# Graph attention, second layer: PSUM sums of one sign read by one instruction over four banks

## The edit

The reduction of one sign of a unit becomes one instruction over all four banks (`sum_parts`), and it waits for the last matmul of that sign. Only the negative sums of the last unit are taken by two instructions, three banks and then one. The semaphores go with it: TensorE signals the end of its sweep, as it did, and no longer each bank but in the last unit, and it waits once for a sign's reduction, not four times.

```diff
--- before.py
+++ after.py
@@ -186,7 +186,7 @@
         mx1, mx1_ps, arg1, bd_ready = sem("mx1"), sem("mx1_ps"), sem("arg1"), sem("bd_ready")
         v_f32, v_hi, v_rest, v_mid, v_ready = sem("v_f32"), sem("v_hi"), sem("v_rest"), sem("v_mid"), sem("v_ready")
         signs, own_signs, masks, negs = sem("signs"), sem("own_signs"), sem("masks"), sem("negs")
-        pos_done, group_done, bank_done, reduced = sem("pos_done"), sem("group_done"), sem("bank_done"), sem("reduced")
+        pos_done, group_done, banks_done, reduced = sem("pos_done"), sem("group_done"), sem("banks_done"), sem("reduced")
         h_summed, h_mean_ps, h_mean_set = sem("h_summed"), sem("h_mean_ps"), sem("h_mean_set")
         combine_step = sem("combine_step")
         x1_in = [sem(f"x1_in{s}") for s in range(2)]
@@ -632,16 +632,16 @@
 
                 for i in range(HT):
                     b = i // BANK_TILES
-                    if g == 0 and i % BANK_TILES == 0 and not (isinstance(u, int) and u == 0):
-                        pe.wait_ge(reduced, u * (2 * BANKS) + (k * BANKS + b + 1 - 2 * BANKS))
+                    if g == 0 and i == 0 and u:
+                        pe.wait_ge(reduced, 2 * u + k - 1)
                         pe.nop(nofuse=True)
                     for j in range(GT):
                         at = i % BANK_TILES * 3 * HW
                         ins = pe.matmul(ps[:, BANKS * k + b, at:at + 3 * HW], slots[g % SLOTS][:, i, j, :].bitcast(FP8),
                                         V[:, g * GT + j, k, :], start=(g == 0 and j == 0 and i % BANK_TILES == 0),
                                         stop=(g == GROUPS - 1 and j == GT - 1), skip_group_check=True)
-                    if g == GROUPS - 1 and i % BANK_TILES == BANK_TILES - 1 and i < HT - 1:
-                        ins.then_inc(bank_done, 1)
+                    if u == UNITS - 1 and k == 1 and g == GROUPS - 1 and i == HT - BANK_TILES - 1:
+                        ins.then_inc(banks_done, 1)
                 ins.then_inc(done, 1)
 
             def positive(u, g):
@@ -916,19 +916,25 @@
                 dve.wait_ge(v_mid, h * VBATCHES + (b + 1))
                 dve.tensor_tensor(v_part(b, 2), work[:, b % 2], v_part(b, 1), ALU.subtract).then_inc(v_ready, 1)
 
+            def sum_parts(k, first, end):
+
+                return dve.tensor_reduce(R[:, k, first * BANK_TILES:end * BANK_TILES].rearrange("p (b t) c -> p b t c", t=BANK_TILES),
+                                         ps[:, BANKS * k + first:BANKS * k + end, 0:BANK_TILES * 3 * HW]
+                                         .rearrange("p b (t s c) -> p b t c s", t=BANK_TILES, s=3), X_AXIS, ALU.add)
+
             def reduce_banks(h, c, k):
 
                 u = h * HALVES + c
                 if k == 0 and not (isinstance(u, int) and u == 0):
                     dve.wait_ge(combine_step, u * COMBINE_STEPS)
-                for b in range(BANKS):
-                    if b < BANKS - 1:
-                        dve.wait_ge(bank_done, u * (2 * BANKS - 2) + (k * (BANKS - 1) + b + 1))
-                    else:
-                        dve.wait_ge(group_done if k else pos_done, u * GROUPS + GROUPS)
-                    dve.tensor_reduce(R[:, k, b * BANK_TILES:(b + 1) * BANK_TILES],
-                                      ps[:, BANKS * k + b, 0:BANK_TILES * 3 * HW].rearrange("p (t k c) -> p t c k", t=BANK_TILES, k=3),
-                                      X_AXIS, ALU.add).then_inc(reduced, 1)
+                if isinstance(u, int) and u == UNITS - 1 and k == 1:
+                    dve.wait_ge(banks_done, 1)
+                    sum_parts(k, 0, BANKS - 1)
+                    dve.wait_ge(group_done, u * GROUPS + GROUPS)
+                    sum_parts(k, BANKS - 1, BANKS).then_inc(reduced, 1)
+                else:
+                    dve.wait_ge(group_done if k else pos_done, u * GROUPS + GROUPS)
+                    sum_parts(k, 0, BANKS).then_inc(reduced, 1)
 
             def combine(h, c, step):
 
@@ -939,7 +945,7 @@
                 if step:
                     dve.wait_ge(combine_step, u * COMBINE_STEPS + step)
                 else:
-                    dve.wait_ge(reduced, u * (2 * BANKS) + 2 * BANKS)
+                    dve.wait_ge(reduced, 2 * u + 2)
                 if step == 0:
                     for k in range(2):
                         ins = dve.tensor_tensor(R[:, k], R[:, k], AC[:, k, rows, hs].to_broadcast([P, HT, HW]), ALU.mult)
```

## What the kernel has to compute

```python
h = (x @ W).reshape(N, H, D)                      # N = 4096, H = 4, D = 32
si = jnp.einsum('nhd,d->nh', h, a1)
sj = jnp.einsum('nhd,d->nh', h, a2)
e = si[:, :, None] + sj.T[None, :, :]
e = jnp.where(e > 0, e, ALPHA * e)
e = jnp.where(adj[:, None, :] > 0, e, NEG_INF)
attn = jax.nn.softmax(e, axis=-1)
out = jnp.einsum('nhm,mhd->nhd', attn, h).reshape(N, H * D)
# then layer norm with gamma and beta, and x is added
```

## Baseline

| what | value |
|---|---|
| median of 3 runs | 691.12 us (687.49 to 691.31) |
| profiled execution | 689.46 us |
| its span | 687.6 us |
| VectorE busy | 603.2 us, 88% of the span |
| TensorE matmuls busy | 584.0 us, 85% |
| ScalarE busy | 515.8 us, 75% |
| reductions of the second layer (L929) | 64, together 34.0 us |
| share of the matmuls of L640 in the chain that ended last | 20% of the span |

### Its profile

One profiled execution on the slowest core, in us unless ns is written; L12 is line 12 of the kernel. 1 busy time (PEld: TensorE's weight loads), 2 busy tenths in 40 slices (PEclk: granted clock), 3 DMA queues, 4 the chain that ended last, 5 costly groups with the idle time before them and its releaser, 6 DMA issues.

```text
span 687.6 us, 22846 instructions
## 1 busy us (share of the span) xinstructions
PE 584.0 (85%) x9440; PEld 499.6 (73%) x9440; DVE 603.2 (88%) x1058; ACT 515.8 (75%) x502; POOL 53.4 (8%) x107
## 2 busy tenths in 40 slices
PE   2769899999998927999988989988999989999900
PEld 2635555655665517998988989988999989999900
DVE  5899878787777657889999999999999999999965
ACT  3564435444443369999999998999999999999514
POOL 0001323122332210000000000000000000000000
PEclk9999999999999957999999999999999999999955
DMA  7983898998999511010020030020020120100032
GB/s 278 389 341 128 321 334 305 342 333 295 346 330 344 153 39 33 4 45 22 3 63 3 3 63 4 3 63 3 3 64 3 26 40 2 33 3 3 3 122 92
DMA packets 44111, 85.69 MB, mean 125 GB/s; under 512 B 3456, under 2 KB 25088, under 8 KB 44032
## 3 DMA queue, kind: packets, MB, share of 16 engines
q1 hardware_dynamic: 38704, 82.13, 35.1%
q10 hardware_dynamic: 5328, 2.36, 1.2%
HBM read 80.22 MB, written 4.26 MB: 123 GB/s over the span
## 4 chain that ended last, share of the span: by engine, by line
DVE 32%; PE 23%; DMA 20%; issue 13%; ACT 8%; DVEq 3%; ACTq 0%; SPq 0%
PE ps L640 20%; DMA arena<-in_adj 15%; ACT arena L400 6%; DVE arena L868 6%; DVE arena L968 5%; DVE mask L696 4%; DVE arena L975 2%; DVE arena L945 1%; DVE arena L929 1%; DMA mask<-in_b_fc 1%; DMA arena<-si_rows 1%; DVE mask L701 1%; PE ps L587 1%; DVE arena L908 1%; DMA out_rows<-late 1%
## 5 line engine op out<-in xcount | busy, mean ns | idle before, releaser
L640 PE MATMUL ps<-arena 128*128 128x99 bf16 x8192 | 372.4, 208 | 27.1 <-DVE arena L968 19.4
L640 PEld LDWEIGHTS ps<-arena 128*128 128x128 fp8e4 x8192 | 368.7, 97 | 30.9 <-issue 30.5
L400 ACT ACTIVATE arena<-arena,sj 128x2048 int8<-128x2048 f32 x192 | 366.5, 1988 | 7.5 <-PE ps L640 5.7
L587 PE MATMUL ps<-arena 128*128 128x388 bf16 x1024 | 178.7, 327 | 5.5 <-DVE arena L790 5.5
L968 DVE SCALAR_TENSOR_TENSOR arena<-arena,mask 128x2048 uint32<-128x2048 uint32 x64 | 146.2, 2284 | 8.3 <-ACT arena L400 8.3
L587 PEld LDWEIGHTS ps<-arena 128*128 128x128 fp8e4 x1024 | 100.0, 98 | 68.6 <-issue 6.3
L696 DVE TENSOR_SCALAR mask<-arena 128x1024 int32 (+1 forms) x108 | 76.9, 714 | 19.3 <-DMA arena<-in_adj 16.6
L868 DVE TENSOR_SCALAR arena<-arena 128x2048 int8<-128x2048 f32 x64 | 81.3, 1270 | 0.1
L975 DVE TENSOR_SCALAR arena<-arena 128x2048 uint32<-128x2048 uint32 x64 | 78.1, 1220 | 0.0
L351 ACT ACTIVATE arena<-mask 128x2048 int16 (+1 forms) x32 | 61.1, 1909 | 10.1 <-PE ps L587 4.0
L415 ACT ACTIVATE mv<-mv,eps 128x1 f32<-128x1 f32 x31 | 9.1, 295 | 75.9 <-DVE mv L818 75.9
(11 more groups left out here) (110 smaller groups left out, 351.7 us busy)
## 6 DMA issues: line engine op xcount, KB each, us to landing
arena<-in_adj SPq DMA_DIRECT2D x108, 512.0 KB, 5.1
mask<-in_adj SPq DMA_DIRECT2D x5, 2048.0 KB, 21.4
arena<-si_rows SPq DMA_DIRECT2D x8, 1024.0 KB, 9.2
hfeat<-in_x SPq DMA_DIRECT2D x4, 512.0 KB, 5.8
x_rows<-arena ACTq DMA_DIRECT2D x32, 64.0 KB, 4.2
late<-x_rows SPq DMA_DIRECT2D x6, 256.0 KB, 2.9
out_rows<-late SPq DMA_DIRECT2D x6, 256.0 KB, 3.2
arena<-x_rows SPq DMA_DIRECT2D x2, 256.0 KB, 3.7
```

The costliest lines, as they stand in the source:

```text
L400: act.activation(slots[g % SLOTS][:, :, j, :].bitcast(I8), sib[c].rearrange("p (t i) -> p t i", t=HT), ACT.Sign, bias=bias).then_inc(signs, 1)
L587: ins = pe.matmul(acc[s][:, 0:G_COLS], ring[:, s, j].bitcast(FP8), G[:, j, :], start=(j == 0), stop=(j == T - 1))
L640: ins = pe.matmul(ps[:, BANKS * k + b, at:at + 3 * HW], slots[g % SLOTS][:, i, j, :].bitcast(FP8), V[:, g * GT + j, k, :], start=(g == 0 a ...
```

## Expected

TensorE and VectorE hand work to each other without slack, VectorE busy nearly all the time, so its order decides. 8.4 + 3.5 - 0.8 - 0.3 = +10.8 us gives 702.0 us, between 695.5 and 706.0.

## Timing with the edit

Change in run time: +1.8%.

The changed kernel takes 703.2 us (700.8 to 705.25, six runs) beside 690.8 us (687.49 to 694.45, six runs). The ratio is 1.018, 95% interval 1.014 to 1.022: slower by 12.4 us. The profiled execution took 701.59 us with a span of 699.7 us, 12.1 us more than before.

The account below looks back on a forecast made before the run.

Parts of the forecast that it names:

- The main cause: Second-layer boundaries: one merged instruction can't start before the sign's last matmul; 8.4 us for negative sums, 3.5 for positive.
- the delay would vanish in slack: TensorE finishes before VectorE arrives at each boundary; fifteen savings of 0.2 us give 688 us; faster by over 1%: 0.03.
- A merged reduction takes about 1.8 us and saves 0.2 us where the sums are ready: VectorE's order: four reductions occupy about 1.95 us, one of 1584 elements about 1.8 us, saving about 0.2 us.
- The negative sums cost 1.2 us at each of seven boundaries: Boundaries between units: the merged negative reduction ends 1.2 us later, both engines then follow VectorE; 8.4 us.
- The positive sums cost 1.15 us at three boundaries and save 0.2 us at four: Next mask starts 1.15 us later where TensorE waits only 0.20 us, 3.5 us; the other four save 0.8 together.
- The last unit saves 0.3 us: Reductions of the last unit: merging saves about 0.3 us.
- TensorE loses nothing by its own coarser wait: TensorE's single wait per sign costs nothing, because it also waits for the mask or shifted bits VectorE writes after the reductions.
- TensorE's boundaries all look alike: All seven boundaries between units look alike for the negative sums, so 1.2 us later at each makes 8.4 us.

## Review

### Why the prediction was right

**The main cause, outright.** Seven boundaries between units, with two signs each, make fourteen places. At eleven of them VectorE had read three of the four banks of a sign while TensorE was still sweeping; only the last 0.57 us reduction lay behind the sweep. The merged instruction can't start before the last matmul and then occupies 1.73 us, all of it in the open, and the mask or shift that TensorE needs next stands behind it. TensorE's waits for these two rose from 13.8 to 26.4 us, +12.6, while the span rose by 12.1 us and the time by 12.4. Placing the merged negative reduction two instructions later, with nothing else changed, took the kernel back to 691.35 us, ratio 1.0007 to the kernel before. Keeping the changed waits but four separate instructions made it 708.96 us. So it is the start behind the last bank, at that place in VectorE's order, and not the size of the instruction. That the delay would vanish in slack, the strongest case for a faster kernel, held only at the three places where VectorE came late.

**A merged reduction takes about 1.8 us and saves 0.2 us where the sums are ready: right.** Its records last 1.80 and 1.81 us. At a boundary where VectorE came late, four took 1.91 us of its order (354.57 to 356.48) and the merged one 1.72 us (455.64 to 457.36). The Trainium skill, "VectorE: DVE Perf Modes", section on the TRN2 errata, gives 120 cycles and one per element at 0.96 GHz for an operation from PSUM; by that, an estimate of 1.78 us for 1584 elements and 0.54 us for 396. The trace agrees within some 5% (1.80 and 0.565 us). By the same formula, again an estimate, three instructions fewer would save 0.375 us; the trace shows half of it (0.19), since neighbouring instructions overlap: four of 0.565 us fit into 1.91 us.

**The negative sums cost 1.2 us at each of seven boundaries: right.** TensorE's wait ahead of the next negative sweep went from 0.35 to 1.59 us, 1.24 each, 8.7 us by seven; the trace's sum is 8.6 us.

**The positive sums cost 1.15 us at three boundaries and save 0.2 us at four: right in kind, short by one boundary.** Where TensorE had waited 0.20 us for the mask it now waits 1.44 to 1.51 us, and where it had waited 1.80 us it waits about 1.60. But the first boundary, at about 305 us, belongs with the late ones: TensorE's wait there went from 0.61 to 1.44 us. The waits for masks rose by 4.0 us in all, where 3.5 less 0.8 us had been summed. That step was under-sized by about 1.3 us.

**The last unit saves 0.3 us: not borne out.** Its reductions take 0.3 us less of VectorE's order (1.72 us where it was 1.92, then 1.90 where it was 2.02), but behind the first of them VectorE waits for a transfer anyway, and from the start of the first to the end of the span it took 38.6 us beside 38.3.

**TensorE loses nothing by its own coarser wait: borne out so far as the runs go.** All growth in its waits is ended by the mask or the shift. The kernel with the negative reduction placed later kept the coarser wait and ran at 691.35 us. No run changed that wait alone.

**That TensorE's boundaries all look alike: too simple, without harm to the sum, and that was luck.** TensorE also pauses, once a unit at most, for 0.3 to 3.2 us, and a stretch at the lower clock after a pause costs about 1.5 us more. The forecast had neither. In the profiled executions of the kernel before and of the changed one the pauses were equal (3.3 and 3.4 us) and no such stretch lay in the second layer, and so the forecast of 702 us met 703.2. In the halves they were not: with only the positive sums merged the kernel took 696.74 us and with only the negative ones 703.86 us, 5.7 and 12.8 us above, more than the 12.4 us of both. The waits add (4.0 and 8.8 us); the excess is pauses and the lower clock, as their profiled executions have them (0.2 and 1.4 us in the first, 3.1 and 1.6 in the second). Why these fell out differently is not shown.

### What to carry to other kernels

Before joining several reads behind one wait, look at where the consumer (here VectorE, which reads the sums) stands when the producer (here TensorE) finishes: if it is already there, the pieces were running in the producer's shadow, and joining them puts their whole length behind the last one. The saving of a merged instruction (0.19 us here) is to be set against what had overlapped (1.24 us here). If one instruction is wanted, put it behind other work of the consumer, so that the sums are complete when the consumer arrives. Here that took the loss away (691.35 us) and gained nothing over the four instructions.

### What the runs showed of the hardware

TensorE pauses near the end of a 1024 KB transfer that other engines need. In the kernel before, the transfer was issued at 400.46 us and TensorE stood still from 409.15 to 411.25 with masks and bits ready; with the issue moved half a unit, to 328.55 us, it stood still from 337.23 to 339.35, and the boundary pauses were gone. The pauses hence go with the transfer. They begin 7 to 10.4 us after its issue, at two of the six transfers in the kernel before and at three or four of six in the other runs.

Their end goes with something else in the traces' DMA records. The profile lists 67 packets of instructions on a queue of their own, 16 KB each. In the kernel before, such a packet ran from 311.02 to 311.90 us and the pause ended at 313.30; another ran from 409.01 to 409.89 and the pause ended at 411.25. In all eight traces each of the 28 pauses ends 1.3 to 1.6 us after an instruction packet has, while its end lies anywhere from 1.5 us before to 1.8 us after the landing of the transfer. So it fits that TensorE's next instructions came late because of the transfer. No run changed the fetching of instructions, and it stays an inference.

After such a pause the granted clock can drop to 0.50, the lower of its two levels (1.2 of 2.4 GHz), for some 3 us. It did so after pauses of 0.56, 1.08, 1.32, 1.91, 2.12 and 2.87 us, and did not after pauses of 1.71 us in the changed kernel, 2.10 in the kernel before and 3.23 with the later transfer and the positive sums merged. So the length of the pause alone does not decide. Where the clock dropped, the stretch cost about 1.5 us by its matmuls.
